# Four attention layers on one core: two pairs of layers, each pair in one block of instructions

## The chip, the cores and the metric

The kernel runs on one core of a Trainium2 chip. The metric is the device time of one execution in microseconds (us); before the change its median over three executions is 4201.46 us. Each engine of the core (TensorE, written PE below; VectorE, DVE; ScalarE, ACT; GpSimd, POOL; SyncE, SP) runs its own list of instructions in order and waits on semaphores for the others. SP mostly issues transfers.

## The reference

Eight batches of 256 tokens by 512 features, in fp32, pass through four cross-attention layers, each with the same context of 8 x 256 x 512. Cut to what matters:

```python
def reference(x, ctx_2048, mask_Bx1x2048_bf1, mask_BxS2_bf1, ...):
    # layer 1: channels are the 256 tokens; 16 heads of 16 channels, 512 positions
    x = _L0_xattn_ref(x, ctx_2048, Wq, Wk, Wv, Wo, bo, 16)     # Wo.out + bo + x
    # layer 2: two cross-attentions (layer norm, 16 heads of 128, one learned extra key and value), then an MLP of 2048
    x = _L1_xattn_ref(x, ctx_2048, ctx_2048, ...)
    # layer 3: channels as in layer 1; mean and standard deviation under the attention weights,
    # a masked instance norm of x, out = (xn * std + mean) * mask
    x = _L2_xattn_ref(x, mask_Bx1x2048_bf1, ctx_2048, ...)
    # layer 4: layer norm of the context, 16 heads of 32, key mask, x + tanh(gate) * out
    x = _L3_xattn_ref(x, ctx_2048, mask_BxS2_bf1, ...)
    return x
```

The input also draws weights and biases with other spreads; the computation stays the same. In the code the four layers are named l0, l1, l2 and l3; in this text they are layer one, two, three and four.

## The kernel before

`program` runs four layers one after the other, each in a block of its own: `pair_layer` (l0), `layer1` (l1), `pair_layer` (l2) and `head_layer` (l3). A block ends when all its engines are through, and the next one's first instruction comes after that. The layers hand on their result through tensors in HBM (`x1`, `x2`, `x3`). Each layer takes its buffers in SBUF and PSUM from the same space, so a layer's tiles lie where the one before had others.

`pair_layer` (lines 759 to 1457) writes its order out by hand, batch by batch: a step n from -1 to 8 has 64 visits, in which PE makes the scores of batch n+1, the turned scores of batch n and the weighing of values (lines 1223 to 1236); ACT takes the exponential; DVE finds the maxima. The projections of batch n+2 stand at fixed visits (`VISITS`). High and low parts of queries and keys go to HBM and come back stacked (`part`, `stack`). In step 8 only the tail is left: the sums of the last batch come back (`sums_in`), DVE takes the reciprocal (line 1387), SP writes it and spreads it (`reciprocals`, lines 1041 to 1055), POOL multiplies (`join`, line 1410). In l0 PE then makes two output products (line 1160), ACT adds the bias (line 1261), POOL adds x, and SP stores (`finish`, line 1057). In l2 POOL, DVE and ACT work out the standard deviation (`clip`, the roots of lines 1303 to 1306, `normalize`, lines 1453 to 1457) before the store.

`layer1` (lines 1460 to 2313) works through two halves of four batches; a half is two attentions of eight groups of two heads, and an MLP. Its head is: load ident, eight context tiles and constants, weights of the first group and x (lines 1781 to 1785 and 1739 to 1747); take-in of the context, in which PE turns a tile (line 1810), ACT copies its high part (line 1974) and DVE makes the low part (line 2145); split of the weights (ACT line 2003, POOL line 2104); the first keys on PE (`first(0)`, `first(1)`, line 1901); statistics of x on DVE, their roots on ACT (lines 1979 and 1657); then the normalized x is turned and the first values and queries are made.

`head_layer` (lines 21 to 756), used for l3, has a head of the same kind: loads, constant rows of `ks` and `qs` by memset on DVE and POOL (lines 223, 224 and 754), turned x and normalized context (lines 414, 411, 635), queries and keys of batch 0 (`FIRST`), their parts to HBM (line 551) and back stacked (line 236), the mask by batch through HBM, then the first scores (line 477).

The waits in front of a buffer's use carry the order; the head of a layer in a block of its own needs none on the layer before.

Of the kernel before, what the change touches and what calls it, by code (L numbers as in the profile page):

```python
# [13 lines left out]
P = 128  # L14
# [6 lines left out]
def head_layer(nc, io, kind, src, dst, ctx_stats=None):  # L21
# [3 lines left out]

# [45 lines left out]
    with ExitStack() as c:  # L71
# [3 lines left out]

        wq, wk, wv = (sb(n, [P, KT, OUTW]) for n in ("wq", "wk", "wv"))
        ident = sb("ident", [P, P])
        if not l2:
            wo = sb("wo", [P, 4, DIM if l3 else 2 * P])
            y = sb("y", [P, 2, 512])  # L80
        if l0:
            bo = sb("bo", [P, 2])
        else:
            ones = sb("ones", [P, 32])
            sums = sb("sums", [P, SUMS, NT])
        if l2:
            bqk = sb("bqk", [P, 2, 2])
            bv = sb("bv", [P, 2, OUTW])
            moments = sb("moments", [P, 2, 2, 512])
            y = moments[:, :, 1, :]  # L90
            keep = sb("keep", [P, 512])
            sq = sb("sq", [P, 2, 512])
            small = sb("small", [P, 10, 2])
            eps = sb("eps", [P, 1])
        if l3:
            gam, bet = sb("gam", [P, KT]), sb("bet", [P, KT])
            gate = sb("gate", [P, 2])
            an = sb("an", [P, 2, DIM])
            hT = sb("hT", [P, KT, NT])
            aT = [sb(f"aT{i}", [P, KT, NT]) for i in range(2)]  # L100
        if l2 or l3:
            mask8 = sb("mask8", [BATCHES, NT], U8)
            maskf = sq if l2 else sb("maskf", [BATCHES, 2, NT])
        x_in = [sb(f"x{i}", [P, 2, 512]) for i in range(2)]
        ctx_in = [sb(f"ctx{i}", [P, 2, 512]) for i in range(2)]
        x_res = sb("x_res", [P, 2, 512])
# [6 lines left out]
        pT = sb("pT", [P, RU, 4, NT])  # L113
        compact = sb("compact", [P, 2, COMPACT])
        rinv = sb("rinv", [P, 2, NT])
        oT = [sb(f"oT{i}", [P, 4, NT]) for i in range(2)]
# [109 lines left out]
        block = c.enter_context(nc.Block())  # L226

        @block.sync
        def _(sp):
# [2150 lines left out]
```

## Time and profile before

| | us |
|---|---|
| median of three executions | 4201.46 |
| lowest and highest | 4196.14 and 4202.84 |
| profiled execution | 4203.16 |
| its span, first to last instruction | 4201.4 |
| PE busy in the span | 3828.4 (91%) |
| DVE busy | 2248.2 (54%) |
| ACT busy | 1599.8 (38%) |
| POOL busy | 790.5 (19%) |
| mean granted PE clock | 0.955 of full speed |

Layer one lasts to about 504 us of the span, layer two to about 3048, layer three to about 3697, layer four to the end. The profile's busy times are by engine; a line such as L1810 is the line of the kernel that issued the instruction. In a timeline each row is one instruction or several of the same kind merged: start, duration, engine, line, operation, output and inputs, count, and in brackets how long the engine stood idle before it and what ended that. PE's durations overlap, since matmuls are pipelined. SPq and ACTq rows are transfers being issued, not landing.

### The profile page before, as it was taken

The page shows a single profiled execution, that of the slowest core. Times are in us where ns is not written, and L with a number is a line of the kernel's source. Part 1 is how long each engine was busy: PE and PEld are TensorE (multiplying, and loading weights), DVE is VectorE, ACT ScalarE, POOL GpSimd, SP SyncE. Part 2 cuts the span into 40 slices and gives each one's busy share as a digit, 9 for nine tenths or more (in the row PEclk, how much of TensorE's full clock was granted, in tenths as well). Part 3 has the DMA queues.
Part 4 walks back from the last instruction along what each step waited for, and adds up shares of the span by engine and source line. Part 5 has one row for each costly group of instructions (what it writes and reads, how often), then busy time and mean ns, then how long its engine had stood idle before and what let it go on. Part 6 is the DMA issues. An engine that isn't in the chain of part 4 may idle for free. (4 is left out here: it accounts for less than half of the span.)

```text
span 4201.4 us, 57424 instructions
## 1 busy us (share of the span) xinstructions
PE 3828.4 (91%) x19776; PEld 2677.1 (64%) x19776; DVE 2248.2 (54%) x4755; ACT 1599.8 (38%) x2985; POOL 790.5 (19%) x441
## 2 busy tenths in 40 slices
PE   7999689999899998989999899998969999748996
PEld 2333278888788886878888788886823333236663
DVE  6777265555655555465555655555356667223331
ACT  3777533223332233133223332233126666613342
POOL 2121121111211112121111211112122332320000
PEclk8999889999999999999999999999979999979998
DMA  7676321010110101110111111110065665256663
GB/s 197 190 201 172 109 66 39 29 45 31 41 45 23 45 28 61 63 63 29 39 45 31 41 35 33 45 38 31 30 185 154 166 165 148 79 150 151 161 162 90
DMA packets 258445, 362.80 MB, mean 86 GB/s; under 512 B 28833, under 2 KB 138689, under 8 KB 257745
## 3 DMA queue, kind: packets, MB, share of 16 engines
q1 hardware_dynamic: 238704, 341.88, 28.9%
q10 hardware_dynamic: 19584, 18.88, 1.4%
q8 instruction: 93, 1.52, 0.2%
q14 instruction: 64, 0.52, 0.0%
HBM read 255.50 MB, written 105.17 MB: 86 GB/s over the span
## 5 line engine op out<-in xcount | busy, mean ns | idle before, releaser
L1378 DVE TENSOR_REDUCE l_nmax<-l_R 128x2 f32<-128x1024 f32 x512 | 608.9, 1220 | 284.4 <-PE l_R L1171 282.1
L2019 ACT ACTIVATE l_probs<-l_S,l_nmax 128x257 f32<-128x257 f32 x512 | 244.0, 477 | 1082.9 <-DVE l_nmax L2206 1080.7
L2104 POOL TENSOR_TENSOR l_w<-l_raw,l_w 128x1024 fp32r<-128x1024 f32 x128 | 305.5, 2388 | 1734.6 <-ACT l_w L2003 1734.6
L1289 ACT ACTIVATE l_pT<-l_R 128x1024 f32<-128x1024 f32 x512 | 509.2, 1025 | 180.4 <-PE l_R L1182 175.8
L2206 DVE TENSOR_REDUCE l_nmax<-l_S 128x1 f32<-128x257 f32 x512 | 214.8, 419 | 248.3 <-PE l_S L1861 245.3
L1861 PE MATMUL l_S<-l_k,l_q 128*128 128x257 f32 x1024 | 305.3, 379 | 2.2 <-DVE l_q L2188 2.2
L1481 PE MATMUL l_G<-l_w,l_ctx_hi 128*128 128x256 f32 x1024 | 305.0, 298 | 0.0
L1481 PE MATMUL l_G<-l_hid_hi,l_w 128*128 128x512 f32 x640 | 277.5, 434 | 20.4 <-DVE l_hid_lo L1689 20.4
L1482 PE MATMUL l_G<-l_w,l_ctx_hi 128*128 128x256 f32 x1024 | 289.1, 282 | 0.0
L1483 PE MATMUL l_G<-l_w,l_ctx_lo 128*128 128x256 f32 x1024 | 288.1, 281 | 0.0
L1171 PE MATMUL l_R<-l_ks,l_qs 48*128 48x512 f32 (+1 forms) x1024 | 235.0, 460 | 51.4 <-DMA l_ks<-l_parts 22.4
L1879 PE MATMUL l_V<-l_pT,l_v 128*128 128x256 f32 x1024 | 266.8, 383 | 3.3 <-DVE l_pT L2220 3.3
L1213 PE MATMUL l_O<-l_pT,l_vb 128*33 128x512 f32 x1024 | 260.4, 619 | 6.6 <-ACT l_pT L1289 3.3
L1482 PE MATMUL l_G<-l_hid_lo,l_w 128*128 128x512 f32 x640 | 259.9, 406 | 0.0
L1483 PE MATMUL l_G<-l_hid_hi,l_w 128*128 128x512 f32 x640 | 259.7, 406 | 0.0
L1182 PE MATMUL l_R<-l_qs,l_ks 50*128 50x512 f32 (+1 forms) x1024 | 230.2, 452 | 30.0 <-DVE l_nmax L1378 25.6
L2196 DVE TENSOR_TENSOR l_x<-l_x,l_G 128x512 f32<-128x512 f32 x256 | 176.0, 688 | 133.4 <-PE l_G L1483 133.4
L1171 PEld LDWEIGHTS l_R<-l_ks,l_qs 48*128 48x128 f32 (+1 forms) x1024 | 99.9, 193 | 226.6 <-issue 98.3
L1182 PEld LDWEIGHTS l_R<-l_qs,l_ks 50*128 50x128 f32 (+1 forms) x1024 | 97.2, 188 | 209.5 <-DVE l_nmax L1378 97.2
L1481 PE MATMUL l_G<-l_ctx_hi,l_w 128*128 128x512 f32 x512 | 220.3, 430 | 8.4 <-POOL l_w L2104 8.4
L1481 PE MATMUL l_G<-l_w,l_oT 128*128 128x512 f32 x512 | 220.1, 430 | 4.7 <-DVE l_oT L2228 4.7
L2212 DVE TENSOR_SCALAR l_probs<-l_probs,l_rinv 128x256 f32<-128x256 f32 x512 | 206.2, 403 | 18.2
(224 smaller groups left out, 7819.9 us busy)
## 6 DMA issues: line engine op xcount, KB each, us to landing
l_parts<-l_hi SPq DMA_DIRECT2D x128, 256.0 KB, 3.8
l_qs<-l_parts SPq DMA_DIRECT2D x64, 384.0 KB
l_ks<-l_parts SPq DMA_DIRECT2D x64, 384.0 KB
l_parts<-l_lo SPq DMA_DIRECT2D x64, 256.0 KB, 5.7
l_o_rows<-l_oT SPq DMA_DIRECT2D x64, 256.0 KB, 7.6
l_raw<-in_L_xattn_wk_dram SPq DMA_DIRECT2D x32, 512.0 KB
l_raw<-in_L_xattn_wv_dram SPq DMA_DIRECT2D x32, 512.0 KB, 7.2
l_raw<-in_L_xattn_wq_dram SPq DMA_DIRECT2D x32, 512.0 KB, 5.3
```

Source lines behind the costliest of these rows:

```text
L1171: mm = pe.matmul(bank[:, s, :], qs[b % 2][r, hp, qt * P:(qt + 1) * P], ks[b % 2][r, hp, :], start=True, stop=True, tile_position=(64 * s, 0))
L1182: mm = pe.matmul(bank[:, s, :], ks[b % 2][r, hp, ch * P:(ch + 1) * P], qs[b % 2][r, hp, :], start=True, stop=True, tile_position=(64 * s, 0))
L1213: mm = pe.matmul(O[64 * s:64 * s + 33, :], vb[b % 2][:, ch, h, 0:33], pT[:, k % NP, s, :], start=ch == 0, stop=ch == CH - 1, tile_position ...
L1289: act.activation(pT[:, k % NP, :, :], ring[ring_at["E", n, u] % RING][:, :, :], ACT.Exp, scale=SCALE).then_inc(expd, 1)
L1378: dve.tensor_reduce(nmax[:, hp // 4, hp % 4, :, qt], ring[ring_at["S", n + 1, u] % RING][:, :, :], AX.X, ALU.max, negate=True)\
L1481: eng.matmul(out, a_hi, b_hi, start=first, stop=False)
L1482: eng.matmul(out, a_hi, b_lo, start=False, stop=False)
L1483: return eng.matmul(out, a_lo, b_hi, start=False, stop=last)
L1861: pe.matmul(S[s % 2][:, 0:KEYS], q[p][:, h, bb * L1_TOK + qt * P:bb * L1_TOK + (qt + 1) * P], k[p][:, h, bb, :], start=True, stop=True).th ...
L1879: mm = pe.matmul(V[hb % 2][:, 0:L1_TOK], v[c % 2][:, 2 * bb + ch, h * P:(h + 1) * P], pT[:, hb % 2, ch, :], start=ch == 0, stop=ch == 1)
L2019: act.activation(probs[:, s % 4, :], S[s % 2][:, 0:KEYS], ACT.Exp, bias=nmax[:, s % 4:s % 4 + 1], accum_out=rsum[:, s % 4:s % 4 + 1]).then ...
L2104: pool.tensor_tensor(w[kind][1], r, w[kind][0].bitcast(F32), ALU.subtract).then_inc(w_lo[kind], 1)
```

## The change

Layers one and two share a block, and layers three and four share another. Each layer function no longer opens a block; it returns one function per engine, and some of these are cut into parts: `ahead` (the head of the following layer) is called from inside the list of the layer before, and `rest` after it. `pair_layer` also returns four waits (`free_early`, `free_late`, `outputs_in_dram`, `all_free`) that the following layer puts in front of the uses of its buffers. The order in which tiles are declared changes, and with it their addresses.

Where the parts stand: for layers one and two, SP issues the loads of layer two at the end of step 7, and the loads of x in step 8 behind the rows of the sums and ahead of `reciprocals`; PE takes in the context and makes the first keys at visit 40 of step 8, ahead of the output products of the last batch; ACT's and DVE's parts stand at unit 8 of step 8 (DVE's ahead of the reciprocal of unit 11), POOL's splits of keys and values ahead of its `join`. ACT waits for layer one's last store after the normalized x is scaled. For layers three and four, SP issues the loads of layer four at the end of step 7 and its stacks in step 8 ahead of the last `finish`; PE has layer four behind layer three; ACT's part stands at unit 8 and DVE's at unit 12 of step 8, POOL's constant rows ahead of `join`; SP waits for the last store after `maxima_first`, ACT at the end of layer three. In `head_layer` the code for the other kinds of layer falls away, and with it POOL's memset of rows 0 to 95 of `qs`; DVE's constant rows and mask stand behind the normalized context of batch 0.

```diff
 def head_layer(...)
+    free_late, outputs_in_dram = before
...
+            def loads():
+                sp.dma_start(mask8[:, :], io["l3_mask"]).then_inc(consts_in, 16)
+                sp.dma_start(ident[:, :], io["ident"]).then_inc(consts_in, 16)
...
+                load_x(0, 0)
+                load_ctx(0, 0)
+                sp.dma_start(wq[:, :, :], io["l3_wq"]).then_inc(weights_in["q"], 16)
...
+            def stacks():
+                free_late(sp)
+                outputs_in_dram(sp)
+                load_x(1, 1)
+                load_ctx(1, 1)
+                sp.dma_start(wo[:, :, :], io["l3_wo"]).then_inc(weights_in["o"], 16)
                 sp.wait_ge(maskf_put, 2)
                 sp.dma_start(mask_scr.rearrange("w b n -> b w n"), maskf[0:BATCHES, :, :]).then_inc(maskf_out, 16)
                 sp.wait_ge(maskf_out, 16)
...
+                sp.wait_ge(inited[0], 2)
+                stack(None, 0, 0, 0)
+                sp.wait_ge(lo_put, 4)
+                load_x(2, 0)
+                stack(None, 0, 1, 0)
+
+            def maxima_first():
+                maxima(None, 0, 0)
+                stack(None, 1, 0, 1)
+                sp.wait_ge(v_put, 2)
+                load_ctx(2, 0)
...
+            free_late(pe)
             pe.wait_ge(consts_in, 16 * NCONST)
...
+            def ahead():        # vector
+                free_late(dve)
+                dve.wait_ge(consts_in, 16 * NCONST)
+                for k, what in enumerate(FIRST):
+                    if what[0] == "a":
+                        norm_ctx(None, 0, int(what[1]), int(what[1]))
                 dve.tensor_copy(maskf[0:BATCHES, 0, :], mask8[:, :]).then_inc(maskf_put, 1)
...
+                constant_rows(dve, 0)
+                for k, what in enumerate(FIRST):
+                    piece(None, None, what, 0, k)
...
-            for i in range(2):
-
-                pool.memset(qs[i][0:MASK, :, :].bitcast(F32), 0.0).then_inc(inited[i], 1)
-            constant_rows(pool, 1)
+            def ahead():        # gpsimd
+                free_late(pool)
+                outputs_in_dram(pool)
+                constant_rows(pool, 1)
+                pool.wait_ge(inited[1], 2)
...
 def pair_layer(...)
+        def free_early(eng):
+            moved_out(eng, piece_no["v1", BATCHES - 1])
+            for j in range(4):
+                eng.wait_ge(written[j], 48 * BATCHES)
+
+        def free_late(eng):
+            eng.wait_ge(weighed, LAST)
+            eng.wait_ge(o_moved, OG * BATCHES)
+
+        def outputs_in_dram(eng):
+            eng.wait_ge(o_out[1], 32 * BATCHES)
+            if l2:
+                eng.wait_ge(gathered[1], 16 * BATCHES)
+
+        def all_free(eng):
+            eng.wait_ge(stored, 16 * BATCHES)
...
                 rows_in(n - 1)
+                if n == BATCHES and not l2:
+                    then[1]()
                 part("q0", n + 2)
...
                 load_ctx(n + 3)
+                if n == BATCHES - 1:
+                    free_early(sp)
+                    then[0]()
+                if n == BATCHES and l2:
+                    then[1]()
                 if l2:
                     finish(n - 1)
...
+                    if not l2 and n == BATCHES and v == 40:     # tensor
+                        then[0]()
...
+                    if n == BATCHES and u == 8:                 # scalar
+                        then[0]()
...
+                    if not l2 and n == BATCHES and u == 8:      # vector
+                        then[0]()
                     if exists(n - 1) and u == 11:
...
+                    if l2 and n == BATCHES and u == 12:
+                        then[0]()
...
+                if n == BATCHES:                                # gpsimd, ahead of join
+                    then[0]()
                 if exists(b):
                     join(b)
...
 def layer1(...)
+            def ahead():        # sync
+                free_early(sp)
...                             # ident, context, constants, b1
+                first_weights(0)
+
+            def first_x():
+                free_late(sp)
+                outputs_in_dram(sp)
+                for p in range(2):
+                    load_x(0, p)
...
+            def ahead():        # tensor
+                free_late(pe)
+                pe.wait_ge(consts_in, 48)
+                for t in range(TT):
+                    take_in(0, t)
+                attention(0, keys_alone=True)
...
+                if ph == 0:     # scalar, behind norm.scale
+                    all_free(act)
...
+            def ahead():        # scalar
+                free_late(act)
+                for t in range(TT):
+                    take_in(0, t)
+                split(0, "k", 0)
+                split(0, "v", 0)
...
+            def ahead():        # gpsimd
+                split(0, "k", 0)
+                split(0, "v", 0)
...
+            def ahead():        # vector
+                free_early(dve)
+                dve.memset(epst[:, :], EPS).then_inc(eps_set, 1)
+                for t in range(TT):
+                    take_in(0, t)
...
 def program(nc, io, out):
-            pair_layer(nc, io, "l0", io["x"], x1)
+            l0, before = pair_layer(nc, io, "l0", io["x"], x1)
+            l1 = layer1(nc, io, x1, x2, ctx_stats, before)
+            with nc.Block() as block:
+
+                @block.sync
+                def _(sp):
+                    ahead, first_x, rest = l1[0](sp)
+                    l0[0](sp, ahead, first_x)
+                    rest()
...
+            l2, (_, free_late, outputs_in_dram, all_free) = pair_layer(nc, io, "l2", x2, x3)
+            l3 = head_layer(nc, io, "l3", x3, out, ctx_stats, (free_late, outputs_in_dram))
+            with nc.Block() as block:
+
+                @block.sync
+                def _(sp):
+                    loads, stacks, maxima_first, rest = l3[0](sp)
+                    l2[0](sp, loads, stacks)
+                    maxima_first()
+                    all_free(sp)
+                    rest()
...
```

## Rows read from the trace of the kernel before

**Rows 1.** Busy time by stretch: PE, PEld, DVE, ACT, POOL, granted clock, transfer share, GB/s.

```profile
462.50:478.60 16.10, 14.95 (x88) 4.19 (x84) 0.00 (x0) 12.76 (x15) 2.50 (x2) 1.00 0.08 29
478.60:532.70 54.10, 13.89 (x40) 7.72 (x41) 11.44 (x27) 9.63 (x15) 7.14 (x4) 0.58 0.59 186
702.20:764.40 62.20, 62.20 (x337) 53.25 (x337) 34.67 (x103) 18.74 (x48) 9.52 (x4) 1.00 0.12 38
3637.50:3655.50 18.00, 13.85 (x62) 3.55 (x60) 1.86 (x4) 13.41 (x16) 13.45 (x6) 1.00 0.07 21
3659.70:3747.00 87.30, 20.56 (x80) 17.08 (x80) 18.16 (x27) 12.42 (x24) 31.04 (x11) 0.59 0.48 154
```

**Rows 2.** Timeline of PE at the end of layer one and in layer two's head.

```profile
475.70 2.25 PE L1197 MATMUL l_O<-l_pT,l_vb 128*32 128x512 f32 x16
494.97 3.42 PE L1160 MATMUL l_G<-l_att,l_wo 128*128 128x512 f32 x4 [17.01 <-POOL l_att L1418]
...
518.50 1.97 PE L1810 MATMUL l_S<-l_ident,l_q 128*128 128x128 f32 x8 [17.35 <-DMA l_bet<-in_l_bet_dram]
...
532.73 0.76 PE L1481 MATMUL l_G<-l_ctx_hi,l_w 128*128 128x512 f32 x1 [4.14 <-POOL l_w L2104]
...
541.19 0.60 PE L1672 MATMUL l_T<-l_ident,l_q 128*128 128x128 f32 x4
```

**Rows 3.** Timeline of ACT in the same stretch.

```profile
501.19 0.69 ACT L1261 ACTIVATE l_y<-l_G,l_bo 128x512 f32<-128x512 f32 x1 [2.07 <-PE l_G L1160]
...
531.12 1.28 ACT L1979 ACT_TABLE_LOAD   x1
...
538.01 0.30 ACT L1657 ACTIVATE l_rstd<-l_mv,l_epst 128x8 f32<-128x8 f32 x1 [5.29 <-DVE l_mv L1652]
```

**Rows 4.** Timeline of DVE in the same stretch.

```profile
485.54 0.55 DVE L1387 RECIPROCAL l_compact<-l_compact 128x64 f32<-128x64 f32 x1 [35.97 <-DMA l_compact<-l_o_rows]
...
529.26 0.67 DVE L2145 TENSOR_TENSOR l_ctx_lo<-l_S,l_ctx_hi 128x512 fp32r<-128x512 f32 x1
```

**Rows 5.** Timeline of SP's issues in layer two's head.

```profile
521.51 2.14 SPq L1716 DMA_DIRECT2D l_x<-x  x2
```

**Rows 6.** Transfers from 500 to 545 us: count, KB each, median us from issue to landing.

```profile
l_x<-x SPq DMA_DIRECT2D x2, 1024.0 KB, 10.9
...
x<-l_y SPq DMA_DIRECT2D x1, 512.0 KB, 2.7
...
l_bet<-in_l_bet_dram SPq DMA_DIRECT2D x1, 6.0 KB, 5.2
```

**Rows 7.** Timeline of PE at the end of layer three.

```profile
3657.42 2.24 PE L1213 MATMUL l_O<-l_pT,l_vb 128*33 128x512 f32 x8
```

**Rows 8.** Chain of waits in layer four's head: start, duration, what.

```profile
3712.05 1.94 PE l_G L411 x8
...
3732.12 0.70 DVE l_lo L618
...
3739.51 7.39 DMA l_ks<-l_parts
...
3747.03 1.20 PE l_S L477 x4
```

**Rows 9.** Timeline of DVE over the end of layer three and layer four's head.

```profile
3665.81 0.55 DVE L1387 RECIPROCAL l_compact<-l_compact 128x64 f32<-128x64 f32 x1 [0.96 <-DMA l_compact<-l_sums_by_head]
3687.06 0.69 DVE L1353 TENSOR_SCALAR l_sq<-l_y 128x1024 f32<-128x1024 f32 x1 [20.70 <-POOL l_y L1445]
...
3709.28 1.97 DVE L723 CAST l_maskf<-l_mask 8x256 f32<-8x256 uint8 x1
```

**Rows 10.** Timeline of POOL in the same stretch.

```profile
3694.23 2.34 POOL L1457 TENSOR_TENSOR l_y<-l_y,l_keep 128x1024 f32<-128x1024 f32 x1
...
3707.60 3.51 POOL L223 MEMSET l_ks<- 32x4096 f32 x1
```

**Rows 11.** Timeline of ACT after layer four's first scores.

```profile
3749.12 0.60 ACT L528 ACTIVATE l_hT<-l_G 128x512 f32<-128x512 f32 x1 [17.03 <-PE l_G L414]
```

More of the change, by code:

```diff
@@ L74, in head_layer @@
         sem = lambda n: nc.alloc_semaphore(f"{kind}_{n}")
-        wq, wk, wv = (sb(n, [P, KT, OUTW]) for n in ("wq", "wk", "wv"))
[L77 to L106, printed above, removed]
+        pT = sb("pT", [P, RU, 4, NT])
+        oT = [sb(f"oT{i}", [P, 4, NT]) for i in range(2)]
+        rinv = sb("rinv", [P, 2, NT])
+        compact = sb("compact", [P, 2, COMPACT])
+        x_res = sb("x_res", [P, 2, 512])
+        ident = sb("ident", [P, P])
+        gam, bet = sb("gam", [P, KT]), sb("bet", [P, KT])
+        gate = sb("gate", [P, 2])
+        mask8 = sb("mask8", [BATCHES, NT], U8)
+        x0, ctx0 = (sb(n, [P, 2, 512]) for n in ("x0", "ctx0"))
+        wq, wk, wv = (sb(n, [P, KT, OUTW]) for n in ("wq", "wk", "wv"))
+        wo = sb("wo", [P, 4, DIM])
+        y = sb("y", [P, 2, 512])
+        ones = sb("ones", [P, 32])
+        sums = sb("sums", [P, SUMS, NT])
+        an = sb("an", [P, 2, DIM])
+        hT = sb("hT", [P, KT, NT])
+        aT = [sb(f"aT{i}", [P, KT, NT]) for i in range(2)]
+        maskf = sb("maskf", [BATCHES, 2, NT])
+        x_in = [x0, sb("x1", [P, 2, 512])]
+        ctx_in = [ctx0, sb("ctx1", [P, 2, 512])]
         hi, lo = sb("hi", [P, HL, 512], F32R), sb("lo", [P, HL, 512], F32R)
@@ L1236, in _, with scalar @@
                                 weigh_four(m, part)
-        @block.scalar
-        def _(act):
+        def scalar(act, *then):
             def piece(what, m):
@@ L1396, in _, with gpsimd @@
                             normalize(n - 1)
-        @block.gpsimd
-        def _(pool):
+        def gpsimd(pool, *then):
             def split(what, m):
@@ L1960, in mlp, with rest, scalar @@
                 run_mlp(pe, group)
[L1962 to L1971 removed]
+            def ahead():
[4 more added lines that the diff above has]
+                attention(0, keys_alone=True)
+            def rest():
+                for half in range(HALVES):
+                    attention(2 * half)
+                    attention(2 * half + 1)
+                    mlp(half)
+            return ahead, rest
+        def scalar(act):
             def take_in(half, t):
@@ L2132, in mlp, with rest, vector @@
                 run_mlp(pool, group)
-            for half in range(HALVES):
-                attention(2 * half)
-                attention(2 * half + 1)
-                mlp(half)
-        @block.vector
-        def _(dve):
+            def ahead():
+                split(0, "k", 0)
+                split(0, "v", 0)
+            def rest():
+                for half in range(HALVES):
+                    attention(2 * half)
+                    attention(2 * half + 1)
+                    mlp(half)
+            return ahead, rest
+        def vector(dve):
             def take_in(half, t):
```

368 lines of the change are left out of this document (181 added, 187 removed).

## The prediction

> **What bounds the kernel now.** I read the busy shares by stretch first, then the timelines of each engine around the two boundaries that the change touches, then the chain of waits and the transfers there. In layer two's loop TensorE is busy for all 62.20 us of a group; that part is bound by TensorE and is not touched [rows 1]. At the boundaries it is different. Between 478.6 and 532.7 us, which is layer one's tail and layer two's head, TensorE works 13.89 of 54.10 us, and the tail and the head together need no engine for more than that. Between 3659.7 and 3747.0, which is layer three's tail and layer four's head, it works 20.56 of 87.30 us [rows 1]. Both stretches are chains of short steps on alternating engines, with transfers between them; the change lets two chains run side by side. What it can give is the shorter of the two chains, less what they do to each other.
>
> The program is executed in 4203.2 us with the span at 4201.4, and the median of the runs shown is 4201.5: I make the sum against 4203.2 and take off 1.7 at the end.
>
> **First boundary.** Layer one's last weighing product ends at 477.95 [rows 2]; then comes its tail (sums out, reciprocal, two output products, residual, store), and only then the first load of layer two. In layer two the head takes in the context (TensorE 518.50, last low half on VectorE 529.93 [rows 2, 4], 11.4 us), makes the first keys (532.73 to 541.19, [rows 2]) and takes the root for its first normalization, which ScalarE ends at 538.31 [rows 3]. Everything after hangs on that root, so I follow it.
>
> The moved loads: twenty of SP's issues now stand at the end of layer one's batch step 7. SP's next work there is the last rows of 478.6. In 462.5 to 478.6 the transfer engines are 8% busy [rows 1], so the loads are hidden; the context is needed 16 us after its issue, and the slowest landing in the old head was 10.9 us [rows 6]. If that cover were gone, the price is their own lateness on the take-in, at most 10.9.
>
> The new order. (a) Take-in starts when ScalarE has copied the last output row; a copy of this size took 0.69 [rows 3], so at 478.7, and it ends 11.4 later, at 490.1. (b) VectorE has the take-in ahead of layer one's last reciprocal, which ended at 486.09 [rows 4]: it moves to 490.7, 4.6 later. Behind that reciprocal wait SP's write of it, POOL's product and TensorE's two output products. (c) From the reciprocal's end to the first output product took 494.97 - 486.09 = 8.9 us [rows 2, 4]. But the two loads of x (1 MB each) are now issued on SP ahead of the reciprocal's write, at about 485: SP's issue of them took 2.14 us [rows 5] and they land 10.9 after issue [rows 6]. A load of 6 KB behind 2 MB took 5.2 us [rows 6], so small transfers stand behind large ones of the same queue. Bounds for the write's lateness: nothing, or 485 + 10.9 - 490.9 = 5. I take 2, since 10.9 was measured behind four weight loads that are done here. The output product then starts at 490.7 + 8.9 + 2 = 501.6. (d) TensorE meanwhile makes the first keys, ready at 490.1 + 2.8 + 8.5 = 501.4 (2.8 is 529.93 to 532.73, the split of the weights), so it is not what is late. (e) From the first output product to ScalarE's second copy was 494.97 to 501.88, 6.9 us [rows 2, 3]: 508.5. ScalarE stands in its own order there, so layer two's roots come only now. (f) Table load 1.28 and two roots of 0.30 [rows 3], 1.9: 510.4. The x tiles are in by 496 and their statistics are done ahead of that. The root moves from 538.31 to 510.4: 27.9 us gained.
>
> From this one term goes off. The first value products ran right behind the keys at the full clock; now they follow an idle TensorE. The keys, after an idle stretch, were granted 1.2 GHz at first and 2.4 GHz later: the first product took 0.76 us [rows 2], and the 24 of them 8.5 us. Bounds: nothing, or 3 us. I take 2, and **26 us** for the first boundary, between 22 (write 5 late, clock 3) and 31 (write in time, no clock loss, output products at full clock right after the keys).
>
> **Second boundary.** Layer three's last weighing ends at 3659.66 [rows 7]; layer four's first normalized context is transposed at 3712.05, and its first score comes at 3747.03 [rows 8]. Between these two lie the query and key products, the parts' writes and the stacked loads (the last of which took 7.39) [rows 8]: 35.0 us, unchanged. What starts the chain is now VectorE. It reaches the new code behind the reciprocal that ends at 3666.36 [rows 9]; the first tile of normalized context follows in 0.6 us, at 3667.0. So the score would come at 3702.0 and 45.0 us are gained. The memsets of 3.47 each on VectorE, which stood ahead of that tile, now stand behind it and end about 3677, before the first low half is due; the POOL memset of 96 rows falls away. The loads of layer four (ten on SP, some 4 MB) stand in 3637 to 3655, where the transfers are 7% busy [rows 1].
>
> Two terms go off. First, POOL fills ks and qs of the second buffer as soon as the last rows have left, about 3664, beside VectorE's small steps. A copy of 8x256 on VectorE that began during such a fill took 1.97 us and ended with it (3709.28 + 1.97 against 3707.60 + 3.51) [rows 9, 10]. There are two fills of 3.5. Bounds: nothing, or 7.0 us. I take 4, one fill and a little, because VectorE's steps come between. Second, ScalarE may not go on in layer four until layer three's last store has landed. That tail is late itself: VectorE's clip now stands behind the last low half at 3667.0 + 20.8 = 3687.8 (20.8 is 3712.05 to 3732.82 [rows 8]); from there to y it took 9.5 us before (3687.06 to 3696.57 [rows 9, 10]), plus a table load of 1.28: 3698.6. SP issues the store behind fourteen stacked loads, about 3700, and it lands 2.7 us later alone [rows 6]; behind the stacked loads up to 8 later, by the 7.39 that one of them took [rows 8]. ScalarE is wanted 2.1 us after the first score [rows 8, 11], at 3704.1. Bounds: nothing, or 4. I take 2. The second boundary gives 45 - 4 - 2 = **39 us**, between 34 and 45.
>
> VectorE and POOL want SBUF in that stretch, and the Trainium skill has a rule on it, in SBUF — State Buffer, section SBUF: two separate sides: the port pair that the two engines share is an exclusive lock for a whole instruction, and whoever comes second waits. By that rule VectorE stands out both fills if POOL slips in again between its steps, and the first term is 7 and not 4; the copy of 1.97 us agrees with the lock.
>
> **Sum.** 26 + 39 = 65 us; 4203.2 - 65 = 4138.2, and against the median 1.7 less: **4136.5**. With the low ends 22 + 34 = 56: 4145.5; with the high ends 31 + 45 = 76: 4125.5. The two block ends that fall away and the removed fill are inside these differences already. The passage from layer two to layer three keeps its block end.
>
> **Rivals.**
> 1. Forecast, 4136.5, its own range 4122 to 4150: chance 0.62.
> 2. Both fills block VectorE: the first score at 3709, second boundary 36, time 4139.5. For it: the copy that ended with the fill [rows 9, 10]. Against: the fills can only start when the last rows are out. Chance 0.18; inside the forecast's range. This is also what the Trainium skill's rule gives (SBUF — State Buffer, SBUF: two separate sides).
> 3. Layer one's tail is what becomes late: VectorE's reciprocal, the x loads ahead of the write, POOL's splits ahead of its product and SP's order add up, and the output products come 12 us later than I put them (weights, rows and x, more than 6 MB by the shapes in the code, still in the queue). First boundary 26 - 12 = 14, time 4148.5; with the second at its low end 4153.5. For it: small transfers stand behind large ones [rows 6]. Against: the transfers are idle in 462 to 478 [rows 1]. Chance 0.12.
> 4. The joining brings nothing: the waits for layer one's or three's last store hold ScalarE before the long chains and the heads run as before; then the time is 4201.5 less the two block ends, some 4195 to 4201. Against: these waits stand behind the roots and behind the first pieces in the code. Chance 0.03.
> 5. Slower. The loops of layer two now lie elsewhere in one longer program, with their tiles at other addresses. TensorE is busy for all of a group's 62.20 us [rows 1], so nothing would cover a longer issue. 24 of the groups run in a loop, 1493 us; if each took 5% more, 75 us, the gain would be gone and the time 4211. It decides from 4.9% (65 + 8 over 1493). For it: nothing but the missing cover. Against: the instructions of a group are the same. Chance 0.05.
>
> About 0.2%, 8 us, can be told from no change. Cases 1 to 3 are faster by far more: 0.92; case 4 is the 0.03 of no change, case 5 the 0.05 of slower. Range 4122 to 4155, which leaves out case 4, 5 and the ends of the forecast.
>
> **What would show it.** Right: the first context transposes start within 2 us of layer one's last weighing; layer two's root ends near 510; the first output product comes near 502 with the reciprocal's write landing behind the x loads; layer four's first score near 3705 on the old scale, with no gap between the layers' instructions on SP. Wrong: take-in or the first keys waiting for a load; TensorE waiting at layer one's output products beyond 507; a normalized context tile more than 7 us late; layer two's group longer than 62.2; ScalarE waiting more than 4 us for the last store.

## The result, and the profile after

The changed kernel takes 4141.5 us (median of four executions, 4136.6 to 4147.5) against 4201.6 (4196.1 to 4202.8) for the kernel before: 60.1 us less, a ratio of 0.986 with a 95% interval of 0.9848 to 0.9873. The forecast was 4136.5. The profiled executions are 4141.2 (span 4139.4) and 4203.2 (span 4201.4), 62.0 us apart.

Where the 62.0 us come from is read first from five rows, which give the first and the last start of a line's instructions. In order they are layer one's weighing, layer two's, layer three's, layer four's first scores and layer four's weighing, all of the changed kernel (count, shortest/median/longest in ns, first to last start in us):

```profile
L1212 PE MATMUL l_O<-l_pT,l_vb x1024: 589/593/1061, 87.3 to 480.7; 128*32 128x512 f32 x171
L1915 PE MATMUL l_V<-l_pT,l_v x1024: 379/379/795, 562.0 to 2814.9; 128*128 128x256 f32 x171
L1228 PE MATMUL l_O<-l_pT,l_vb x1024: 589/592/1065, 3111.0 to 3629.0; 128*33 128x512 f32 x171
L468 PE MATMUL l_S<-l_ks,l_qs x256: 277/363/691, 3674.3 to 4067.9; 97*128 97x256 f32 x128
L448 PE MATMUL l_O<-l_pT,l_vb x512: 376/403/636, 3729.8 to 4105.9; 128*32 128x256 f32 x171
```

From the last start of one line to the first of the next is the passage between two layers. The same rows of every profiled execution (E1 and so on are the experiments below) give:

| us between starts | first passage: layer one's last weighing to layer two's first | within layer two | within layer three | layer three's last weighing to layer four's first scores | second passage: to layer four's first weighing |
|---|---|---|---|---|---|
| before | 106.3 | 2256.8 | 519.5 | 87.9 | 133.3 |
| after | 81.3 | 2252.9 | 518.0 | 45.3 | 100.8 |
| E1 first join alone | 81.8 | 2252.3 | 521.4 | 87.3 | 133.7 |
| E2 second join alone | 106.3 | 2251.5 | 518.2 | 45.0 | 100.4 |
| E3 no wait for the store | 85.3 | 2252.4 | 514.3 | 45.4 | 91.5 |
| E3b store from ACT | 83.0 | 2252.5 | 511.2 | 45.2 | 94.4 |
| E4 POOL's fills held | 81.4 | 2252.8 | 521.4 | 44.3 | 98.1 |
| E5 x behind | 77.7 | 2252.8 | 511.9 | 45.3 | 100.6 |
| E56 and reciprocal amid take-in | 77.9 | 2252.7 | 521.6 | 45.9 | 100.9 |
| E8 fills spread | 81.7 | 2252.3 | 516.1 | 46.6 | 101.7 |
| E9 all fills on POOL | 81.4 | 2252.8 | 511.9 | 42.4 | 97.4 |
| E359 three edits together | 78.3 | 2252.7 | 515.0 | 43.2 | 90.4 |

The two passages gained 25.0 and 32.5 us, 57.5 together. The other 4.5 us of the profiled difference lie outside them, and 3.9 of them in layer two; the other differences, up to 3.3 us either way, nearly cancel. E2, where layer two's code is that of the kernel before, ran it in 2251.5: so these 3.9 us are not the join's, and with one trace of the kernel before they are put down to that execution. Layer three differs by up to 10.4 us from one profiled execution to the next, so that single edits are read from the passages and not from the medians. The passages scatter too, as each is one execution: the first, in the seven kernels that join layers one and two and leave x ahead, from 81.3 to 85.3; the second, in the four kernels that join layers three and four and have no edit there (the changed kernel, E2, E5, E56), from 100.4 to 100.9.

**First passage.** In the changed kernel's timelines of PE, DVE, SP and ACT (start, duration, engine, line, what; idle time before it and who ended it in brackets) stand:

```profile
482.02 1.06 PE L1846 MATMUL l_S<-l_ident,l_q 128*128 128x128 f32 x8 [0.76 <-PE l_O L1212]
495.63 0.77 PE L1508 MATMUL l_G<-l_ctx_hi,l_w 128*128 128x512 f32 x1 [4.15 <-POOL l_w L2159]
503.07 0.40 PE L1510 MATMUL l_G<-l_ctx_hi,l_w 128*128 128x512 f32 x1
506.39 3.31 PE L1175 MATMUL l_G<-l_att,l_wo 128*128 128x512 f32 x4 [2.92 <-POOL l_att L1438]
...
492.76 0.54 DVE L1406 RECIPROCAL l_compact<-l_compact 128x64 f32<-128x64 f32 x1
...
490.17 1.06 SPq L1740 DMA_DIRECT2D l_x<-x  x2
493.33 0.33 SPq L1055 DMA_DIRECT2D l_reciprocals<-l_compact  x1
499.14 2.44 SPq L1065 DMA_DIRECT2D l_rinv<-l_reciprocals  x4
...
513.20 1.28 ACT L2024 ACT_TABLE_LOAD   x1
514.70 0.29 ACT L1684 ACTIVATE l_rstd<-l_mv,l_epst 128x8 f32<-128x8 f32 x1
```

The take-in starts 0.8 us after the last weighing, where it stood 40.5 us behind it [rows 2]. The root ends at 515.0, 33.7 us after the last weighing's end (481.26) against 60.4 before [rows 2, 3]. Between the reciprocal's write (493.33) and the loads that need it (499.14) lie 5.8 us, and PE waits 2.9 us for what follows from them.

**Second passage.** The chain of waits (start, duration, what) goes like this:

```profile
3660.88 2.51 DMA l_parts<-l_lo
3663.47 0.71 SPq L223
...
3671.08 1.08 SPq L233
3672.20 12.47 DMA x<-l_y
3684.70 0.61 ACT l_hT L519
...
3685.35 1.11 PE l_G L402 x4
```

and PE's and ACT's timelines like this:

```profile
3674.28 1.19 PE L468 MATMUL l_S<-l_ks,l_qs 97*128 97x256 f32 x4 [15.19 <-DMA l_ks<-l_parts]
...
3685.35 1.11 PE L402 MATMUL l_G<-l_ident,l_an 128*128 128x128 f32 x4 [7.36 <-ACT l_hT L519]
...
3688.06 5.39 PE L415 MATMUL l_G<-l_hT,l_wq 128*128 128x256 f32 x16
...
3684.70 1.09 ACT L519 ACTIVATE l_hT<-l_G 128x512 f32<-128x512 f32 x2 [20.76 <-DMA x<-l_y]
```

The first scores come 44.7 us after the last weighing's end (3629.56) against 87.4 [rows 7, 8]. Then a new link is on the path: layer three's last store, 12.47 us in flight. ACT stands idle for 20.8 us and the store is what ends it; some 12 of these it would have waited for PE anyway (12.6 in E3 below). ACT's next piece, the copy l_hT of turned x tiles, stood 2.1 us after the first scores [rows 8, 11], now it stands 10.4 after them; PE idles 7.4 us and makes the query product after it in 5.4 us at a granted clock of 0.68; in E3 below, without that idle time, it takes 3.7 at 1.00.

The head's first piece shows the second loss. VectorE's and POOL's rows:

```profile
3635.70 0.55 DVE L1406 RECIPROCAL l_compact<-l_compact 128x64 f32<-128x64 f32 x1 [3.28 <-DMA l_compact<-l_sums_by_head]
3636.16 5.91 DVE L627 TENSOR_SCALAR l_an<-l_ctx,ctx_stats 128x512 f32<-128x512 f32 x2
...
3642.19 0.27 DVE L718 TENSOR_SCALAR l_maskf<-l_mask 8x256 f32<-8x256 uint8 x1
3643.38 3.47 DVE L203 MEMSET l_ks<- 32x4096 f32 x1 [0.91 <-issue]
...
3634.55 3.51 POOL L203 MEMSET l_ks<- 32x4096 f32 x1 [11.50 <-DMA l_o_rows<-l_oT]
3638.00 3.79 POOL L204 MEMSET l_qs<- 32x4096 f32 x1
```

The pair of normalized tiles takes 5.91 us and ends 0.3 us after POOL's second fill (3641.79). PE's transposes show the two tiles apart: it gets the first at 3638.49, 0.4 us after the first fill's end, and the second at 3642.22, 0.4 us after the second's.

### The profile page after: what moved, and what is told of

Read it like the earlier page. It is cut to its first block and busy times, and to the rows that moved or that the text cites. A ratio compares the mean times of both kernels' runs of the same rounds, so it can differ in the third digit from the quotient of the medians.

```text
span 4139.4 us, 57394 instructions
## 1 busy us (share of the span) xinstructions
PE 3822.6 (92%) x19776; PEld 2672.7 (65%) x19776; DVE 2255.0 (54%) x4755; ACT 1600.7 (39%) x2985; POOL 785.4 (19%) x439
```

## The experiments

**E1 and E2, one join at a time.** The functions of the kernel before stand in for those of the other two layers, each in its own block:

```diff
 # E1: layers one and two joined; E2 the other way round
-            l3 = head_layer(nc, io, "l3", x3, out, ctx_stats, (free_late, outputs_in_dram))
-            with nc.Block() as block:
...
+            pair_layer_before(nc, io, "l2", x2, x3)
+        with nc.cleanup_on_exit():
+            head_layer_before(nc, io, "l3", x3, out, ctx_stats)
```

E1: 

> Only layers one and two share a block; layers three and four stay as in the kernel before, each in a block of its own. Theory: each boundary gives its own share, and the 9.2 us by which the stretch between the boundaries was shorter in the changed kernel's profiled execution (3102.2 against 3111.4 us) is variation from one execution to the next. Then this kernel keeps the first boundary's 24.2 us: 4201.6 - 24 = about 4177 us (4172 to 4182). First value product of layer two again about 46 us after layer one's last weighing, and the second boundary's first scores again 87 us after layer three's last weighing. Rival: the joined start leaves layer two itself faster, and the 9.2 us belong to the join: about 4168 us. Second rival: the second boundary only pays together with the first (a joined program has one pause less to pay): about 4195 us.

E2: 

> Only layers three and four share a block; layers one and two stay as in the kernel before. Theory: the second boundary's own share, which is 42.7 us up to the first scores less 9.6 us of the wait for layer three's last store, 33 us: 4201.6 - 33 = about 4169 us (4164 to 4174), with ACT's first hT piece again some 21 us idle behind that store. Rival, that layer two's faster run belongs to the second program's shape and not to chance: below 4162 us. Second rival, that the store was late only because layer two's end was elsewhere in time: the wait on ACT under 5 us and the time about 4162 us.

Measured: E1 4173.6 us (ratio 0.9931, 0.9916 to 0.9946), E2 4167.8 (0.9922, 0.9909 to 0.9935), before in the same runs 4203.9. That is 30 and 36 us less, both in their expected ranges; the two sum to 66, within their intervals of the 60 that both give together. By the table the passages keep their values to 0.5 us whether the other join is there or not, and E1 and E2 run layer two in nearly the same time (2252.3 and 2251.5): the shares are separate, the rival that the joins need each other falls, and so does the one that the faster layer two belongs to a join. In E2 ACT waits as long for the store:

```profile
3706.52 1.08 ACT L519 ACTIVATE l_hT<-l_G 128x512 f32<-128x512 f32 x2 [20.66 <-DMA x<-l_y]
```

**E3, the wait for the store moved to where it is needed.** Layer four's first exponential is the first write over layer three's output.

```diff
-                    all_free(act)      # program, between layer three and layer four
...
+                            if it is None and k == 0 and n == 0:      # ACT's slot of layer four
+                                all_free(act)
                             act.activation(pT[:, t % RU, W * i:W * i + W, :], ...
```

> The changed kernel, with ACT's wait for layer three's last store moved from the start of its part of layer four to its first exponential, the first write that lies over that output; SP's order is the same. Theory: this wait is the term that was mis-sized. ACT's first hT piece goes from 10.4 us after the first scores back to about 2 us after them, PE's stall of 7.4 us ahead of the transposed context goes, and with it the slow first query product (5.4 us against 3.7): 8 to 9.6 us off, 4132 us (4130 to 4135) against 4141.5. Rival: another wait stands right behind it (the next batch's rows or its stacked loads, which queue on SP behind the same store), and less than 3 us come back: 4139 us or more.

Measured: 4132.8 us (ratio to before 0.9828, 0.9812 to 0.9843), 8.7 us under the changed kernel; the second passage is 9.3 us shorter (91.5 against 100.8) with the first scores where they were. ACT's and PE's rows, to be read beside those above:

```profile
3677.79 1.20 PE L468 MATMUL l_S<-l_ks,l_qs 97*128 97x256 f32 x4 [15.34 <-DMA l_ks<-l_parts]
...
3681.34 0.72 PE L402 MATMUL l_G<-l_ident,l_an 128*128 128x128 f32 x4
...
3683.66 3.72 PE L415 MATMUL l_G<-l_hT,l_wq 128*128 128x256 f32 x16
...
3679.87 0.60 ACT L519 ACTIVATE l_hT<-l_G 128x512 f32<-128x512 f32 x1 [12.58 <-PE l_G L405]
```

ACT's piece is 2.1 us behind the scores again, PE's gap of 7.4 us is gone and the query product is back at 3.72. SP still issues the store behind the stacked loads, and it is as late as before (12.4 us); it lands at 3688.0, and ACT's first exponential, which waits for it now, comes at 3721.3 behind PE. No other wait stood behind this one.

**E3b, the same store from ACT's queue.** ACT issues it itself and then waits for it.

```diff
+        def last_out(act):
+            act.wait_ge(y_put, BATCHES)
+            act.dma_start(rows(dst)[BATCHES - 1], y[:, :, :]).then_inc(stored, 16)
...
+                    last_out(act)
                     all_free(act)
```

> The changed kernel, with layer three's last store issued on ACT's own queue as soon as its output is there, instead of on SP's queue behind fourteen stacked loads; ACT's wait for it stays where the change put it. Theory: the store took 12 us to land (3.5 is the median of layer three's eight) because it stood in line behind the stacked loads on one queue. From ACT's queue it lands in 3 to 5 us, ACT's first hT piece comes at most 1 to 2 us after the first scores' point, and the time is that without the wait, 4132 us (4130 to 4136). Rival: the engines that carry both queues are busy with the stacked loads all the same, it lands after 9 us or more, and the time stays at 4139 to 4142 us; or it takes its share from the stacked loads, and the first scores come later by what the store gains.

Measured: 4134.3 us (0.984, 0.9822 to 0.9858); the second passage 94.4, two thirds of E3's gain. The transfers of that stretch (KB each, us from issue to landing) and ACT's rows:

```profile
l_x<-x SPq DMA_DIRECT2D x1, 512.0 KB, 8.6
x<-l_y ACTq DMA_DIRECT2D x1, 512.0 KB, 8.5
```

```profile
3667.77 0.42 ACTq L954 DMA_DIRECT2D x<-l_y  x1
3676.31 1.09 ACT L519 ACTIVATE l_hT<-l_G 128x512 f32<-128x512 f32 x2 [16.11 <-DMA x<-l_y]
```

Both theories hold a part. Out of the line it lands in 8.5 us instead of 12.5, so the place behind the stacked loads cost 4.0; but beside them it still takes 5.4 us more than the 3.1 that is the median of layer three's other seven stores. (The 3.5 of the expectation is the median of sixteen stores, those of layer one among them.) The transfer engines are 90% busy or more in every slice of its flight, so the 5.4 us are put down to sharing them with the loads; that was argued from this and not tried by itself. The rival that the loads pay for it falls: the first scores come 45.2 us after the weighing, 45.3 in the changed kernel. The Trainium skill says of this, in DMA: Bandwidth & Descriptors, Issuing engines are not separate DMA queues, that transfers of all issuing engines run on the same 16 DMA engines and interleave. The 8.5 agrees with it; its further word, that another issuer saves only the time of issuing, does not fit here, where the landing came 4.0 us sooner.

**E4, POOL's fills held until VectorE has normalized the first pair.**

```diff
                 outputs_in_dram(pool)
+                pool.wait_ge(an_put, 2)
                 constant_rows(pool, 1)
```

> The changed kernel, with POOL's two fills of constant rows in layer four's head held until VectorE has normalised the first context pair. Theory: the fills (3.51 and 3.79 us) held VectorE's pair, 5.91 us in the changed kernel against 0.98 before; now the pair takes about 1.0 us, the first transposes, the query product and everything to the first scores come 3.5 to 5 us earlier, about 41 us after layer three's last weighing instead of 44.7: 4137 us (4135 to 4140) against 4141.5. Rival: something else held the pair (its rows, or the joining of batch seven on POOL, which now comes later, is what the end waits for): no gain, 4141 to 4144 us.

Measured: 4139.7 us (0.9852, 0.9835 to 0.987), not to be told from 4141.5; the first scores come 1.0 us earlier, where 3.5 to 5 were expected, and the second passage is 2.7 shorter. VectorE's rows show that the cause was right and that the next in line took most of the gain:

```profile
3641.94 0.91 DVE L627 TENSOR_SCALAR l_an<-l_ctx,ctx_stats 128x512 f32<-128x512 f32 x2
...
3642.96 3.68 DVE L718 TENSOR_SCALAR l_maskf<-l_mask 8x256 f32<-8x256 uint8 x1
3647.55 3.47 DVE L203 MEMSET l_ks<- 32x4096 f32 x1 [0.91 <-issue]
3651.82 3.47 DVE L204 MEMSET l_qs<- 32x4096 f32 x1 [0.80 <-issue]
3655.33 0.69 DVE L610 TENSOR_TENSOR l_lo<-l_G,l_hi 128x512 fp32r<-128x512 f32 x1
...
3642.99 3.51 POOL L203 MEMSET l_ks<- 32x4096 f32 x1 [14.23 <-DVE l_an L627]
3646.44 3.66 POOL L204 MEMSET l_qs<- 32x4096 f32 x1
```

The pair is back at 0.91, and the first query product starts 3.5 us sooner after the last weighing. The fill now holds the small mask operation instead (3.68 us; 0.27 in the changed kernel), and VectorE's own two fills end so late that the first low half, which ACT's high half had been ready for at 3651.57, starts at 3655.33.

**E5 and E56, the x loads behind the reciprocals, and the reciprocal earlier.** E5 calls the loads of x after the last `reciprocals`; E56 also lets VectorE take in five context tiles, make the reciprocal, and then take in three.

```diff
-                if n == BATCHES and not l2:
-                    then[1]()
                 part("q0", n + 2)
...
                     reciprocals(n - 1)
+                    if n == BATCHES:
+                        then[1]()
```

E5: 

> The changed kernel, with layer two's two x loads issued on SP behind the reciprocals of layer one's last batch (the write and the two broadcast loads), not ahead of them. Theory: the write waits for nothing then and lands in about 1.5 us instead of 5.8, POOL's product comes 4.3 us earlier, and the output product is held by the keys ahead of it on PE alone: its idle time of 2.9 us goes (4.9 us in another run of the same start), and 2 to 3 us come off: 4138.5 us (4136 to 4140). Rival: the x loads now land later by some 6 us and the statistics over them become the last wait ahead of the roots: no gain or a loss of up to 3 us, 4141 to 4145 us. Second rival: what stood ahead of the write is the four loads of the attention rows, not x: the write still takes 4 us or more.

E56: 

> As the kernel before this in the list (x behind the reciprocals), and VectorE's reciprocal of layer one's last sums stands after five of the eight take-in tiles instead of after all. Theory: the reciprocal comes 3.6 us earlier, POOL's product some 8 us earlier than in the changed kernel, but PE has the keys to finish first, so that nothing more than 0 to 0.5 us is won over the kernel with x behind alone, and take-in ends 0.5 us later: 4138.5 us (4136 to 4140), no idle time of PE ahead of the output product in either. Rival: the output product can stand among the keys, or the shorter chain frees SP's queue and x too: another 3 us, 4135 us.

Measured: E5 4136.4 us (0.9848, 0.983 to 0.9866), E56 4133.7 (0.9841, 0.9823 to 0.9858); the first passage 77.7 and 77.9 against 81.3. E5's rows of SP and PE, and the row of its write among the transfers:

```profile
492.12 0.34 SPq L1055 DMA_DIRECT2D l_reciprocals<-l_compact  x1
493.58 2.42 SPq L1065 DMA_DIRECT2D l_rinv<-l_reciprocals  x4
496.13 1.06 SPq L1740 DMA_DIRECT2D l_x<-x  x2
...
502.01 1.88 PE L1175 MATMUL l_G<-l_att,l_wo 128*128 128x512 f32 x4
```

```profile
l_reciprocals<-l_compact SPq DMA_DIRECT2D x1, 32.0 KB, 1.4
```

The write lands in 1.4 us, as it did before the change, with the loads of the attention rows still ahead of it: so the x loads had held it for 4.4 (by up to 6.2 in the other kernels that have x ahead, where it took 5.8 to 7.6). PE goes from the keys to the output product without a gap, and at 1.88 us for four instead of 3.31. E56 makes the reciprocal earlier still and wins nothing in the passage: PE goes from the keys to the output product without a gap in both, so the keys are the bound then. Its median lies below the expected range although the passage came as expected. The rival of a late x falls, as the statistics were done in time.

**E8 and E9, where the other fills go.** E8 puts one of VectorE's fills ahead of its reciprocal and gives the other to POOL; E9 gives POOL all four.

```diff
 # E9
+                pool.wait_ge(an_put, 2)
+                for i in range(2):
+                    constant_rows(pool, i)
-                constant_rows(pool, 1)
...
-                constant_rows(dve, 0)
```

E8: 

> The changed kernel with POOL's fills held until the first context pair is normalised, as in the run with the fills alone, and with VectorE's two fills taken out of the way of the low halves: one stands in VectorE's idle time ahead of the last reciprocal, the other is POOL's first. Theory: the run with POOL's fills held had the query product 3.5 us earlier, but the first low half then waited 3.9 us for VectorE's own two fills (3.47 us each), and the first scores came only 1.0 us earlier. With both out of the way the first low half follows its high half by under 1 us, and the first scores come 41 to 42 us after layer three's last weighing (44.7 in the changed kernel): 4138 us (4136 to 4140). Rival: POOL's three fills hold VectorE's low halves as they held the context pair, or delay the joining of layer three's last batch, and the first scores stay at 44 us or more.

E9: 

> The changed kernel with all four fills of layer four's head on POOL, behind VectorE's normalising of the first context pair; VectorE has none. Theory: VectorE's reciprocal and pair stand where they stood in the run with POOL's fills held (query product 10.0 us after layer three's last weighing, 13.5 in the changed kernel), and the first low half follows its high half by under 1 us (it waited 3.9 us for VectorE's fills there; 0.03 in the run with the fills spread, where the pair was late for VectorE's early fill). The first scores come 41 to 42 us after that weighing, 3.3 us earlier than in the changed kernel: 4138 us. Price: POOL's joining of layer three's last batch comes up to 4 us later, and ACT still waits for its store, so that the store's wait may take back 1 to 4 us of it, the total then between 4138 and 4141 us. Rival: the fills on POOL hold VectorE's low halves, or the first scores are set by something else than the first low half: first scores at 44 us or more.

Measured: E8 4133.0 us (0.984, 0.9822 to 0.9858) and E9 4131.5 (0.9844, 0.982 to 0.9868), but by the passages E8 won nothing (first scores 46.6, second passage 101.7) and E9 won 3.4 (97.4). E8's median is 8.5 and E9's 10.0 us under the changed kernel's; what the passages do not account for in that was not found. E8's expectation missed, and VectorE's rows say where:

```profile
3637.65 3.47 DVE L202 MEMSET l_ks<- 32x4096 f32 x1 [0.91 <-issue]
3641.15 0.55 DVE L1418 RECIPROCAL l_compact<-l_compact 128x64 f32<-128x64 f32 x1
3641.62 0.91 DVE L633 TENSOR_SCALAR l_an<-l_ctx,ctx_stats 128x512 f32<-128x512 f32 x2
```

VectorE's small steps ahead of the fill ended at 3636.74 in this execution, and the fill with its 0.9 of issue runs to 3641.12. SP issued the load of the sums at 3635.45; in the changed kernel the reciprocal began 1.7 us after that issue (3634.02 to 3635.70), so here it could have begun at 3637.1 and began at 3641.15, 4.0 late. The idle time of 3.3 us that the edit counted on had shrunk to 0.4, since the steps ahead of it themselves came later. In E9 there is no fill on VectorE, and the low half starts 0.03 us after its high half is out (3639.87), beside one of POOL's fills:

```profile
3639.90 0.69 DVE L610 TENSOR_TENSOR l_lo<-l_G,l_hi 128x512 fp32r<-128x512 f32 x1 [4.74 <-ACT l_hi L526]
...
3638.56 3.51 POOL L203 MEMSET l_ks<- 32x4096 f32 x1
```

**E359, three edits together:** E3, E5 and E9.

> Three edits together on the changed kernel: ACT's wait for layer three's last store only ahead of its first exponential, layer two's x loads behind the last reciprocals, and all four fills on POOL behind the first context pair. Theory: the three sit in different places and add up: 9.3 us of the wait, 3.6 us of the x loads and 3.3 us of the fills, with POOL's late joining now costing nothing since nothing waits for the store. From layer one's last weighing to layer two's first weighing 77.8 us (81.3 in the changed kernel), from layer three's last weighing to layer four's first 88 us (100.8): 4141.5 - 16 = 4125.5 us (4121 to 4130), against 4201.5 before a gain of 76 us. Rival: with the store late, SP, which issues it ahead of layer four's next loads, holds those back, and the fills' part is lost again: 4129 us.

Measured: 4121.6 us (4118.1 to 4126.7; 0.9816, 0.9792 to 0.984, before in the same runs 4200.8), 79 us under the kernel before and 20 under the changed one. The passages are 78.3 and 90.4: 3.0 and 10.4 us shorter than in the changed kernel. So they add up for the most part, 13.4 us of the 16.2 expected by the passages; the median's 20 holds 6.5 us more that the passages do not show.

Of the 2.4 us that the second passage is short of the 12.8 hoped for, 0.8 stand ahead of the scores (43.2 against 42.4 in E9) and 1.1 between scores and weighing (47.2 against 46.1 in E3). In that stretch one of PE's value products took 5.0 us, in E3 3.6; why was not followed further. The rival that the late store holds back SP's next loads finds no support: SP issues it at 3665.9, and its next issue, at 3691.6, waits for the first maxima.

## Why the prediction came out as it did

The mechanism was the forecast's, two chains of short steps run side by side, and the time lies in its range. The sum was 26 + 39 = 65 us; the passages gave 25.0 + 32.5 = 57.5. Two terms were mis-sized, one of them badly: the 32.5 lie below the 34 that the forecast gave as the second boundary's low end, and one of its signs of being wrong came, ScalarE held by the last store for more than 4 us.

*First passage, 26 forecast.* (a) The take-in came as forecast, 0.8 us after the weighing and 10.8 long (11.4). (b) The reciprocal ended 12.0 after the weighing (12.7 forecast). (c) **The write's lateness behind the x loads was put at 2 us, and it was 4.4** [rows 6]: the row of 5.2 us for a small load behind 2 MB was the nearest, and the term was argued down for weight loads that were through; E5 shows that x alone does it. SP also issued the x loads 8.9 us after the weighing, where about 7 was reckoned. The output product came 25.1 after the weighing instead of 23.7. (d) The keys ended at 503.5, 22.2 after it (23.4): not late, as forecast, but E56 shows that they are next in line, 2.9 us behind. (e) and (f) were 6.8 and 1.8 (6.9 and 1.9). So the root won 26.6 instead of 27.9. The passage won 25.0 of the root's 26.6, so that 1.6 is lost behind the root, where 2 was put for the clock. The first value products did run at 0.41 us each, with a granted clock of 0.55 from 516.4 to 524.0, and later at 0.28, with 1.00, but that these 1.6 us are the clock's alone was not tried. The nearness of 25.0 to 26 is in part luck: over the joined starts with x ahead the passage lies between 81.3 and 85.3, so that the gain is 21 to 25.

*Second passage, 39 forecast.* The 45.0 us of the two chains side by side held: without fills in the way the first scores came 42.4 us after the last weighing's start where they stood 87.9, 45.5 less (E9). The fills cost 2.9 us at the scores (45.3 against 42.4 in E9), 4 forecast. POOL's did block as the second rival has it, both of them, yet the query product was only 3.5 us late; the 2.9 include VectorE's own two fills, which the forecast put at nothing, but which hold the first low half for 1.8 us in the changed kernel and for 3.8 when POOL's are held (E4). **The term that failed is ScalarE's wait for layer three's last store: 2 us forecast, bounds 0 to 4, and 9.3 measured (E3).** Two steps made it. The output was 3.0 us later than reckoned (41.9 us after the last weighing, 38.9 forecast), since the fills that delayed the low halves delayed VectorE's clip too. And the store was given 2.7 us alone and up to 8 more behind the stacked loads; it took 12.5. Of these, 4.0 were its place in SP's line, and 5.4 are put down to the engines it shares with the stacked loads (E3b). The forecast's own terms did not allow its bound either: a store issued at 3700 that lands 2.7 + 8 later is there at 3710.7, 6.6 us after the 3704.1 at which ScalarE was wanted, and the bound was put at 4. A nearer row stood in the trace before: layer one's eight stores of this size, most of them issued on SP among its stacked loads, took 9.2 us in the median. The forecast also named the price of ScalarE's lateness only as a shift. PE's idle stretch of 7.4 us cost it 1.7 more, as the query product after it ran in 5.4 instead of 3.7; the two together are 9.1 of the 9.3.

*The fills and the shared port.* The profile before showed one operation that ended with a fill. The runs show who is held. A tensor_scalar in SBUF is: 5.91 against 0.91 us for the pair, 3.68 against 0.27 for the mask. A memset, which reads no tile, is not: VectorE's of 3.47 at 3647.55 in E4 ran beside POOL's of 3646.44 and took 3.47 as always. Nor is a low half with one operand in PSUM: 0.69 at 3639.90 in E9, beside POOL's fill of 3638.56. Nor is it fills alone that hold: in layer two's head the first pair of normalized x tiles took 3.12 us before the change and ended 0.3 us after POOL's split of 2.39 us beside it (541.73), and it took 1.00 in E5, where that split was over. The Trainium skill has this division in SBUF — State Buffer, section Who interferes with whom: it counts copies, casts and tensor_scalar among the operations of VectorE that can take the port pair shared with POOL, and leaves out one with at most one input in SBUF outside those modes. The traces agree in each of these cases.

*The other rivals.* Layer one's tail was late by 1.5 us and not by 12, so the third fell. The fourth named the wait that failed, but that wait cost 9.3 us and not all. The fourth, no gain, and the fifth, a slower loop of layer two, fell with the 57.5 us and with 2251.5 to 2252.9 us within layer two in every other kernel, which is no more than the 2256.8 before.

The 60.1 us of the medians are nearer to the 65 than the 57.5 of the passages. By the ratio's interval the medians leave room for 53 to 64 us, in which the 57.5 lie too; that nearness is luck and proves nothing for the sum.

## What to carry to other kernels

When the head of one stage is moved under the tail of another, list what each queue will now carry ahead of the tail's own small transfers, and price those by what was seen behind bulk, not alone: here 1.4 us became 5.8, and 3.1 became 12.5. Put a wait for a buffer at the first instruction that writes over it, not at the seam in the code: that was worth 9.3 us. And when a lock or a wait is taken away, ask what stands next in line before counting the gain: E4 won 1.0 of 3.5 us at the first scores, because VectorE's own fills took the rest.

## What was not expected of the hardware

Layer three took between 511.2 and 521.6 us in twelve profiled executions, each of another kernel. Its code differs little among them, and in E5 and E56, where it is the same, it took 511.9 and 521.6. The row of the turned scores in layer three, first in E3b (511.2) and then in E1 (521.4), each with its idle time and who ended it:

```profile
L1202 PE MATMUL l_R<-l_qs,l_ks 51*128 51x512 f32 x502 | 112.2, 449 | 14.9 <-DVE l_nmax L1400 14.7 <-ACT l_pT L1310 0.2
```

```profile
L3546 PE MATMUL l_R<-l_qs,l_ks 51*128 51x512 f32 x502 | 112.7, 451 | 22.2 <-DVE l_nmax L3742 21.9
```

Of the 10.2 us between the two, 7.3 are PE's idle time ahead of these scores, for VectorE's maxima. Between E5 and E56 it is 4.8 of 9.7 (17.2 and 22.0), and PE's busy time makes up 4.5 more, at a granted clock of 0.98 and 0.96. What makes it differ was not tried and stays open. It is larger than most of the single edits: medians of five executions could not put E4 to E9 in order.
